# Expert gates copied to 64 partitions straight from one SBUF partition, with one semaphore per pair of experts

### What does this kernel compute?

```python
# per image: tokens of a 56x56 picture with 64 channels, plus one class token
t = unfold3x3(x)                                  # 9 neighbours of each pixel
h = (t * sigmoid(relu(t @ W1 + b1) @ W2 + b2)) @ W3 + b3
h = concat([cls_tok, h])
h = h + attn_block(layernorm(h))                  # rmsnorm, linear attention, a second rmsnorm
f = layernorm(h)
logits = softmax(relu(f @ router_w1 + router_b1) @ router_w2 + router_b2)
top_w, top_i = top_k(logits, 2);  w = softmax(top_w)         # 2 of 6 experts
h1 = relu(f @ expert_w1 + expert_b1);  h2 = relu(h1 @ expert_w2 + expert_b2)
out = h + sum_k w_k * (h2 @ expert_w3 + expert_b3)[top_i_k]
```

### What was edited?

For steps 1 to 4 the store of the twelve gate rows to DRAM and the two loads that copied them to 64 partitions are gone. In their place SyncE issues, for each of the three pairs of experts, four DMAs; each reads one row, which is one SBUF partition, 64 times with a step of zero and writes it to 64 partitions of `gate_sp`. The gate multiply waits for its own pair's four DMAs instead of for all of the step, and ScalarE's next write of `gates_c` waits for all twelve. The fixed lists of all engines and the tables of PSUM banks are ordered anew (the same calls, but for three of the four single filler products at the end: 3, 13, 18, 21 become 2, 7, 18); those parts are cut below to a sample.

```diff
-GATE_LOADS = 2
+GATE_LOADS = 4
...
-        gate_saved = [sem(f"gate_saved{k}") for k in range(2)]
-        gate_loaded = [sem(f"gate_loaded{k}") for k in range(2)]
+        gate_loaded = [[sem(f"gate_loaded{k}_{ep}") for ep in range(E // 2)] for k in range(2)]
...
-            def save_gates(f):
-
+            def spread_gates(f, ep):
                 nt, tw, n = size(f)
-                sp.wait_ge(gatesc_set, f)
-                if f > 2:
-                    sp.wait_ge(gate_loaded[f % 2], 16 * GATE_LOADS * ((f - 1) // 2))
-                for img in range(2):
-                    sp.dma_start(gates_d[f % 2][E * img:E * img + E, 0:n],
-                                 gates_c[f % 2][64 * img:64 * img + E, 0:n]).then_inc(gate_saved[f % 2], 16)
-
-            def spread_gates(f):
-                nt, tw, n = size(f)
-                sp.wait_ge(gate_saved[f % 2], 32 * ((f + 1) // 2))
-                if f > 2:
+                if ep == 0:
+                    sp.wait_ge(gatesc_set, f)
+                if f > 2 and ep == 0:
                     sp.wait_ge(gh_set, E * (f - 2))
-                if f == 2:
-
+                if f == 2 and ep == 0:
                     sp.wait_ge(setup_w2_low, 2)
                     sp.wait_ge(ew1_low_set, 1)
                 for top in range(2):
-                    rows = gates_d[f % 2][top:2 * E:2, 0:n]
-                    sp.dma_start(gate_sp[f % 2][half(top), :, 0:n],
-                                 rows.unsqueeze(0).to_broadcast([C, E, n])).then_inc(gate_loaded[f % 2], 16)
+                    for img in range(2):
+                        row = 64 * img + 2 * ep + top
+                        gates = gates_c[f % 2][row:row + 1, 0:n]
+                        sp.dma_start(gate_sp[f % 2][half(top), ep + E // 2 * img, 0:n],
+                                     gates.unsqueeze(1).to_broadcast([1, C, n])).then_inc(gate_loaded[f % 2][ep], 16)
...
-            load_flat(8); load_tall(8); save_gates(1); spread_gates(1); save_gates(2); spread_gates(2); store_out(1)
-            save_gates(3); spread_gates(3); save_gates(4); spread_gates(4); store_out(2); store_out(4); store_out(3)
-            store_out(5); store_out(6); store_out(7); store_out(8)
+            load_tall(8); load_flat(8); spread_gates(1, 0); spread_gates(1, 1); spread_gates(1, 2); spread_gates(2, 0)
+            spread_gates(2, 1); store_out(1); spread_gates(2, 2); spread_gates(3, 0); spread_gates(3, 1)
+            spread_gates(3, 2); spread_gates(4, 0); spread_gates(4, 1); store_out(2); spread_gates(4, 2); store_out(3)
+            store_out(5); store_out(4); store_out(6); store_out(7); store_out(8)
...
                 if f > 2:
-                    act.wait_ge(gate_saved[f % 2], 32 * ((f - 1) // 2))
+                    for ep in range(E // 2):
+                        act.wait_ge(gate_loaded[f % 2][ep], 16 * GATE_LOADS * ((f - 1) // 2))
...
-                    dve.wait_ge(gate_loaded[f % 2], 16 * GATE_LOADS * ((f + 1) // 2))
+                    dve.wait_ge(gate_loaded[f % 2][j // 2], 16 * GATE_LOADS * ((f + 1) // 2))
...
-            residual(6); result(3); mean_sq_b(6); inverses(8); q_scaled(7); variance_b(5); out_sum(3); rms_normed(6)
-            gate_hidden(4, 0); gate_hidden(4, 1); normed_b(5); gate_hidden(4, 2); gate_hidden(4, 3); sum_v(6)
+            residual(6); q_scaled(7); inverses(8); mean_sq_b(6); result(3); variance_b(5); gate_hidden(4, 0)
+            gate_hidden(4, 1); out_sum(3); rms_normed(6); normed_b(5); gate_hidden(4, 2); gate_hidden(4, 3); sum_v(6)
```

More of the change, by code:

```diff
@@ L130 @@
 SETUP_B2 = 1
[L133 removed]
+W1_B = (0, 0, 0, 2, 6, 6, 0, 4)
 W2_B = (
@@ new lines @@
+W3_B = (6, 6, 6, 0, 0, 4, 2, 6)
+XT_B = (4, 6, 3, 0, 6, 6, 0, 0)
+U_B = (4, 4, 1, 5, 1, 7, 2, 6)
+Q_B = (4, 2, 2, 4, 6, 6, 4, 4)
+KV_B = ((0, 5), (5, 4), (3, 5), (7, 5), (1, 0), (4, 7), (0, 1), (6, 3))
+KVO_B = (2, 1, 4, 7, 1, 2, 1, 3)
+KVJ_B = (7, 3)
+WO_B = (3, 7, 7, 4, 1, 2, 0, 5)
+Y_B = (0, 1, 0, 1, 6, 2, 3, 1)
+RT_B = (1, 4, 7, 7, 1, 6, 0, 4)
+LG_B = (0, 4, 7, 4, 2, 4, 5, 4)
+GT_B = (3, 3, 2, 5, 5, 0, 5, 2)
+H1_B = (
+    (0, 4, 2, 3, 0, 2),
+    (2, 1, 2, 5, 4, 5),
+    (1, 6, 1, 0, 2, 3),
+    (4, 1, 4, 6, 5, 4),
+    (3, 0, 6, 1, 2, 5),
+    (7, 0, 1, 3, 0, 7),
+    (3, 6, 1, 3, 5, 4),
+    (4, 0, 2, 1, 0, 4),
@@ L165 @@
 )
 H2_B = (
[L167 to L174, removed]
-)
-EO_B = (5, 3, 5, 7, 5, 6, 1, 0)
-OUT_B = (5, 3, 0, 2, 1, 2, 4, 1)
+    (5, 6, 4, 3, 1, 6),
+    (3, 2, 3, 7, 4, 5),
+    (5, 7, 0, 2, 0, 3),
+    (1, 0, 7, 1, 4, 5),
+    (0, 3, 2, 6, 4, 5),
+    (6, 1, 7, 4, 0, 2),
+    (6, 0, 1, 7, 6, 5),
+    (6, 7, 5, 4, 6, 3),
+)
+EO_B = (4, 0, 7, 7, 2, 7, 3, 7)
@@ L178 @@
+OUT_B = (4, 1, 6, 7, 7, 3, 2, 6)
 SP_B = (
[L179 to L182, removed]
-)
[L184 to L188, removed]
+    (7, 6, 2, 4, 1, 7),
+    (0, 2, 3, 5, 1, 5),
+    (1, 7, 5, 2, 4, 3),
+    (4, 5, 3, 2, 0, 1),
+)
+FILL_B = (0, 0, 5, 0, 0, 0, 0, 6, 0, 0, 0, 0, 0, 0, 0, 0, 0, 0, 7, 0, 0, 0, 0, 0)
@@ L191, in build @@
+KVW_B = (7, 6)
+DEN_B = (7, 2, 6, 3, 7, 7, 6, 3)
+DT_B = (3, 2, 2, 6, 0, 0, 6, 1)
+INV_B = (3, 3, 6, 3, 4, 3, 0, 1)
 def build(nc, x, pack, raw_weights, gates_d, out):
@@ new lines, in _ @@
+            pe.wait_ge(nq_set, 1); pe.wait_ge(qf_set, 1); w2(3, 0); w2(3, 1); w1(4, 2); w1(4, 3)
+            pe.wait_ge(th_set, 20); w2(3, 2); pe.wait_ge(th_set, 22); kv_prod(1); w2(3, 3)
+            pe.wait_ge(th_set, 23); w2(3, 4); pe.wait_ge(th_set, 24); channels_u(2); w1(4, 4)
+            pe.wait_ge(th_set, 26); w3(3, 0); w3(3, 1); w3(3, 2); w3(3, 3); w3(3, 4); pe.wait_ge(u_set, 2); w2(4, 0)
+            pe.wait_ge(v_set, 1); pe.wait_ge(kf_set, 1); w2(4, 1); pe.wait_ge(h_set, 3); w2(4, 2)
@@ new lines, in _ @@
+            pe.wait_ge(v_set, 3); pe.wait_ge(kf_set, 3); kv_prod(3)
+            pe.wait_ge(sqa_set, 4); pe.wait_ge(kf_set, 4); w2(5, 1); pe.wait_ge(th_set, 37); kv_outer(2); w1(6, 2)
+            w1(6, 3); pe.wait_ge(th_set, 39); pe.wait_ge(kvsum_set, 2); w2(5, 2); w1(6, 4)
+            pe.wait_ge(v_set, 5); pe.wait_ge(kf_set, 5); q_prod(3); pe.wait_ge(th_set, 41); w3(5, 0); w3(5, 1)
+            pe.wait_ge(h1_set, 6); w2(5, 3); w2(5, 4); pe.wait_ge(kf_set, 6); channels_u(4)
+            pe.wait_ge(th_set, 43); pe.wait_ge(qf_set, 3); w2(6, 0); pe.wait_ge(th_set, 44); w2(6, 1)
@@ new lines, in _ @@
+            pe.wait_ge(th_set, 45); kv_prod(4); pe.wait_ge(th_set, 46); kv_outer(3); w3(5, 2); w3(5, 3)
+            pe.wait_ge(th_set, 49); pe.wait_ge(kvsum_set, 3); w2(6, 2); w2(6, 3); w3(5, 4)
+            pe.wait_ge(kf_set, 8); pe.wait_ge(th_set, 50); q_prod(4); kv_outer(4); pe.wait_ge(h_set, 5); w1(7, 0)
+            kv_join(0); tokens_a(5); den_prod(1); pe.wait_ge(th_set, 53); den_prod(2); w1(7, 1); w1(7, 2); w1(7, 3)
+            den_tokens(1); pe.wait_ge(sqa_set, 5); den_prod(3); kv_wo(0); w1(7, 4)
@@ new lines, in _ @@
+            pe.wait_ge(inv_set, 1); inv_channels(1); den_tokens(2); pe.wait_ge(qf_set, 4); w3(6, 0)
+            pe.wait_ge(qs_set, 1); out_proj(1); pe.wait_ge(h1_high_set, 7); w2(6, 4); channels_u(5)
+            pe.wait_ge(h2_set, 1); inv_channels(2); den_tokens(3); w2(7, 0); pe.wait_ge(th_set, 54); kv_prod(5)
+            pe.wait_ge(qs_set, 2); w2(7, 1); w3(6, 1); pe.wait_ge(th_set, 56); out_proj(2); inv_channels(3)
+            pe.wait_ge(th_set, 57); den_prod(4); w3(6, 2); w3(6, 3); pe.wait_ge(qs_set, 3); den_tokens(4); w2(7, 2)
@@ new lines, in _ @@
+            pe.wait_ge(th_set, 58); pe.wait_ge(kf_set, 9); w2(7, 3); w3(6, 4); pe.wait_ge(th_set, 59); out_proj(3)
+            pe.wait_ge(th_set, 60); inv_channels(4); pe.wait_ge(inv_set, 4); tokens_a(6)
+            pe.wait_ge(th_set, 61); w2(7, 4); pe.wait_ge(kf_set, 10); channels_y(1); w1(8, 0); w1(8, 1)
+            pe.wait_ge(th_set, 62); pe.wait_ge(qs_set, 4); w3(7, 0); w1(8, 2); w1(8, 3)
+            pe.wait_ge(th_set, 63); router(1); w1(8, 4); pe.wait_ge(h2_set, 3); pe.wait_ge(sqa_set, 6); q_prod(5)
@@ new lines, in _ @@
+            pe.wait_ge(y_high_set, 1); pe.wait_ge(y_low_set, 1); logits(1); kv_outer(5); w3(7, 1); w3(7, 2); w3(7, 3)
+            w3(7, 4); pe.wait_ge(h1_high_set, 8); expert_h1(1, 0); pe.wait_ge(kvsum_set, 5); w2(8, 0)
+            pe.wait_ge(h_set, 7); expert_h1(1, 1); pe.wait_ge(f1_set, 1); tokens_a(7)
+            pe.wait_ge(f1_set, 2); out_proj(4); pe.wait_ge(th_set, 64); channels_y(2); gates_channels(1)
+            pe.wait_ge(xt_set, 7); expert_h1(1, 2); pe.wait_ge(h2_set, 4); router(2); expert_h2(1, 0); channels_u(6)
@@ new lines, in _ @@
+            logits(2); pe.wait_ge(y_low_set, 2); pe.wait_ge(f1_set, 5); w2(8, 1)
+            pe.wait_ge(gate_step, 21); kv_prod(6); pe.wait_ge(f1_set, 6); expert_h1(2, 0)
+            pe.wait_ge(th_set, 67); pe.wait_ge(bias_low_set, 1); w2(8, 2)
+            pe.wait_ge(th_set, 68); pe.wait_ge(kf_set, 11); expert_h2(1, 1); pe.wait_ge(th_set, 69); channels_y(3)
+            pe.wait_ge(f1_set, 7); pe.wait_ge(gh_set, 1); expert_h1(2, 1)
```

(143 more changed lines are left out.)

281 lines of the change are left out of this document (43 added, 238 removed), and 12 rows, old and new, of the table W2_B.

### Where does the old version spend its time?

How to read it: one execution, slowest core, us unless ns; L and a number is a source line. 1 busy time by engine, 2 the same in 40 slices (tenths; PEclk the granted TensorE clock), 3 DMA queues, 4 the chain that set the end, 5 groups by cost and what they waited for, 6 DMA issues and landing times.

```text
span 225.1 us, 5999 instructions; the slowest of 8 cores (222.1 to 225.1 us)
## 1 busy us (share of the span) xinstructions
PE 211.6 (94%) x2090; PEld 141.3 (63%) x2090; DVE 165.6 (74%) x458; ACT 152.5 (68%) x361; POOL 101.9 (45%) x85
## 2 busy tenths in 40 slices
PE   7999999999999999999986897999997899999995
PEld 5777776787777767787864474556454464555443
DVE  0365717466277657899988998698997999997963
ACT  3257549692999866887897595846472859678650
POOL 0103125227232248799858456702796937141000
PEclk9999999999999999999999999999999999999999
DMA  6980650060600600300006067056092011010102
GB/s 158 253 257 18 221 213 6 10 218 10 217 0 3 223 6 1 125 0 4 3 5 123 7 115 153 4 122 129 16 223 52 1 40 45 0 44 3 41 3 63
DMA packets 8690, 17.64 MB, mean 78 GB/s; under 512 B 804, under 2 KB 6484, under 8 KB 8660
## 3 DMA queue, kind: packets, MB, share of 16 engines
q1 hardware_dynamic: 8660, 17.26, 28.8%
HBM read 15.57 MB, written 1.68 MB: 77 GB/s over the span
## 4 chain that ended last, share of the span: by engine, by line
PE 67%; DMA 12%; DVE 9%; issue 6%; ACT 2%; SPq 1%; POOL 1%; DVEq 0%; ACTq 0%; POOLq 0%
PE ps L473 11%; PE ps L500 8%; PE ps L523 8%; DMA gate_sp<-gates_d 7%; PE ps L742 5%; PE ps L722 5%; PE ps L708 4%; PE ps L560 3%; PE ps L543 2%; DVE gh L1600 2%; DMA x_tile<-x_rows 2%; PE ps L732 2%; PE ps L508 2%; PE ps L652 2%; PE ps L585 2%
## 5 line engine op out<-in xcount | busy, mean ns | idle before, releaser
L1301 DVE SCALAR_TENSOR_TENSOR gated<-th,x_tile 128x448 f32<-128x448 f32 (+1 forms) x72 | 38.4, 566 | 11.2 <-ACT th L896 7.5
L896 ACT ACTIVATE th<-ps,b_half 128x448 f32<-128x448 f32 (+1 forms) x72 | 38.5, 599 | 7.4 <-PE ps L500 5.4
L1600 DVE SCALAR_TENSOR_TENSOR gh<-ps,eb_neg,gate_sp 128x448 f32<-128x448 f32 (+1 forms) x48 | 28.6, 619 | 5.6 <-DMA gate_sp<-gates_d 2.6
L1114 ACT ACTIVATE f<-ps,packed 128x448 f32<-128x448 f32 (+1 forms) x48 | 26.5, 589 | 7.5 <-PE ps L722 3.9
L473 PE MATMUL ps<-x_tile,packed 128*64 128x224 f32 (+1 forms) x256 | 25.3, 345 | 0.6 <-DMA packed<-pack 0.4
L523 PE MATMUL ps<-gated,packed 128*64 128x224 f32 (+1 forms) x256 | 24.2, 333 | 1.4 <-DVE gated L1301 1.2
L722 PE MATMUL ps<-f,packed 64*64 64x448 f32 (+1 forms) x192 | 20.2, 509 | 3.3 <-ACT th L896 1.5
L1194 POOL TENSOR_TENSOR h_low<-h,h_high 128x448 fp32r<-128x448 f32 (+1 forms) x8 | 8.4, 1046 | 32.9 <-ACT h_high L884 16.6
L473 PEld LDWEIGHTS ps<-x_tile,packed 128*64 128x64 f32 x256 | 17.4, 144 | 6.0 <-DMA packed<-pack 1.0
L742 PE MATMUL ps<-gh,packed 128*64 128x448 f32 (+1 forms) x96 | 20.1, 513 | 0.9 <-DVE gh L1600 0.8
L523 PEld LDWEIGHTS ps<-gated,packed 128*64 128x64 f32 x256 | 16.1, 136 | 7.7 <-DVE gated L1301 1.6
(11 more groups left out here) (172 smaller groups left out, 507.2 us busy)
## 6 DMA issues: line engine op xcount, KB each, us to landing
x_tile<-x_rows SPq DMA_DIRECT2D x6, 672.0 KB, 6.5
gate_sp<-gates_d SPq DMA_DIRECT2D x6, 672.0 KB, 8.6
x_tile<-x_rows SPq DMA_DIRECT2D x6, 560.0 KB, 5.2
x_tile<-x_rows SPq DMA_DIRECT2D x4, 336.0 KB, 5.0
out<-out_t SPq DMA_DIRECT2D x12, 112.0 KB
gate_sp<-gates_d SPq DMA_DIRECT2D x2, 339.0 KB, 5.3
packed<-pack SPq DMA_DIRECT2D x1, 662.0 KB, 10.3
gate_sp<-raw_weights SPq DMA_DIRECT2D x1, 224.0 KB, 5.6
```

What stands on the lines that cost most here:

```text
L896: act.activation(th[g % TH_SLOTS][:, 0:n], bank(W2_B[s - 1][u], n), ACT.Tanh, bias=b2_half[:, u // 2:u // 2 + 1], scale=0.5).then_inc(th_s ...
L1114: act.activation(f1[k % 4][:, 0:n], bank(H1_B[f - 1][j], n), ACT.Relu, bias=cst("eb1")[:, j // 2:j // 2 + 1]).then_inc(f1_set, 1)
L1301: dve.scalar_tensor_tensor(by_tile(gated[g % GATED_SLOTS][:, 0:n]), by_tile(th[g % TH_SLOTS][:, 0:n]), 1.0, x_view(s, u), ALU.add, ALU.mul ...
L1600: dve.scalar_tensor_tensor(gh[k % 4][:, 0:n], bank(H2_B[f - 1][j], n), eb2_neg[:, j:j + 1], gate_sp[f % 2][:, j % 2 * (E // 2) + j // 2, 0 ...
```

### What were the times without the change?

| what | before |
|---|---|
| time, median of 3 runs (range) | 227.5 us (227.18 to 230.72) |
| profiled execution, its time | 226.93 us |
| its span on the slowest core | 225.1 us |
| TensorE busy | 211.6 us, 94% |
| VectorE busy | 165.6 us, 74% |
| ScalarE busy | 152.5 us, 68% |
| share of `gate_sp<-gates_d` in the chain that ended last | 7% |
| VectorE idle before the gate multiply, ended by `gate_sp<-gates_d` | 2.6 us |

### What happened to the run time?

Run time went up by 19.9%.

The changed kernel takes 273.0 us (median of 4 runs, 272.58 to 274.31) against 227.6 us before (median of 4 runs); the ratio is 1.199, with a 95% interval of 1.193 to 1.205. The profiled span is 270.7 us, 45.6 us longer than before.

The account below looks back on a forecast made before the run. Queued gate DMAs bound the kernel: from 115.1 us, 13 + 3 x 26 us end at 206 us; 50 us more make a 256 us span; 1.8 us over the span, less a few us won back, gives 254 us, range 224.5 to 320.

Parts of the forecast that it names:

- the direction: Whole kernel: slower by over 2% at chance 0.60, within 2% 0.22, faster by over 2% 0.18.
- the cause: Gate DMAs of steps 1 to 4: reads from few partitions no longer fit between the steps, so the DMAs queue.
- The rate: Gate DMA reads: 53 GB/s, middle by ratio of 14 and 200 GB/s; a full step 26 us, step 1 13 us.
- What can be gained at most: VectorE's wait for gate loads: it stood still only 2.6 us, so a quicker way gives back about that at most.
- where the queue ends: Gate DMAs of steps 1 to 4: from 115.1 us, 13 + 3 x 26 us end at 206 us.
- the few us won back: Whole kernel: work done meanwhile wins back a few us, leaving about 254 us from a span of 256 us.
- 50 us follow: After step 4's gates: VectorE used them until about 175.2 us before, 50 us before the end; so the span becomes 256 us.
- the 91 us forecast: Gate DMAs of all four steps, run on end: 13 + 3 x 26 us, from 115.1 to 206 us.
- Step 3's gates, forecast at 144.5 us: Gates ready times, taken from the kernel before: 127.15, 144.48 and 157.69 us, too close for steps of 26 us.

### Why was the prediction right about the direction and the cause, and short on the size?

**The main cause.** Each gate DMA reads one SBUF partition 64 times, and the few partitions that are read at a time feed these DMAs at only 58 GB/s, where the loads from DRAM ran at about 200 GB/s. The changed kernel took 273.0 us; with the same DMAs, semaphores and lists, but each DMA reading 64 partitions once, it took 227.9 us, 1.0001 times the kernel before. All of the 45 us hangs on what the DMAs read. The kernel was slower because they queue up and VectorE waits for their copies, as forecast.

**The rate: close, and by luck.** The prediction put 53 GB/s between two bounds, 14 and 200 GB/s, which is a wide bracket whose middle happened to lie near the truth. The runs give the reason for the number: with all rows on partitions 0 to 5 and 32 to 37, in place of 0 to 5 and 64 to 69, it fell to 26.7 GB/s (one issue every 4.3 us) and the kernel took 342.9 us. The Trainium skill's page "SBUF — State Buffer", section "Door 1: The DMA port swizzle", puts partitions 0 to 3 and 32 to 35 behind one port, 64 to 67 behind another, and measures 27.6 GB/s for one port. These runs agree: 26.7 GB/s where the DMAs in flight read behind one port, 58 GB/s where they alternate between two.

**What can be gained at most: borne out, in the new lists.** The prediction held that a quicker way can give back only about the 2.6 us for which VectorE stood still. With copies that landed in 2.3 us the kernel took 227.9 us: nothing measurable came back. Copies as quick as that in the old lists were not run.

**The steps that failed: where the queue ends, and the few us won back.** It was forecast that the gate DMAs run on end from 115.1 to 206 us, that 50 us follow, and that a few us are won back meanwhile: 254 us, 19 us too few. The queue did run nearly on end. From the first issue at 117.8 us to the last landing at 218.1 us the DMAs moved:

```profile
DMA packets 4611, 5.50 MB, mean 55 GB/s; under 512 B 864, under 2 KB 4602, under 8 KB 4602
```

That is close to the 58 GB/s of a full queue, which stood empty only for some 2 us, near 134 us. The gates, 42 full DMAs' worth at 1.98 us, make 83 us of these 100 us, even less than the 91 us forecast. What the sum left out is the rest of SyncE's one list. The output stores of steps 1 and 2 stand among the gate DMAs and took 8.2 us to issue in the same queue, and SyncE waited 7 us in all for the gates of steps 2 and 3. With a start 2.7 us later than forecast, the queue ended 12 us late. The other 7 us lie behind it: 52.6 us from the last landing to the end, instead of 50, and no few us won back. (The 50 us were read from the last but one gate multiply of step 4; the last one started 48.6 us before the end.)

The start times of the four writes of the gates, the last gate multiply of step 4 and the end of the span show how lateness grows from step to step (us):

| | before | changed | 64 partitions read once |
|---|---|---|---|
| gates of step 1 written | 114.4 | 117.4 | 117.1 |
| gates of step 2 written | 126.6 | 133.3 | 129.7 |
| gates of step 3 written | 143.9 | 161.6 | 148.0 |
| gates of step 4 written | 157.1 | 182.3 | 158.9 |
| last gate multiply of step 4 starts | 176.5 | 218.8 | 174.5 |
| end of the span | 225.1 | 270.7 | 225.7 |

The forecast took the times at which gates are ready from the kernel before, but late copies make the next gates late too. In VectorE's fixed list parts of the next step's gate computation stand behind this step's gate multiplies, and the other engines' lists pass the wait on. Step 3's gates, forecast at 144.5 us, show it: VectorE had finished its part at 150.2 us, but ScalarE wrote them only at 161.6 us, as calls ahead of that in its list waited for TensorE, which stood still until a gate multiply of step 2 at 155.0 us. For the end this counted little, since SyncE was itself behind: it waited only 2.3 us for step 3's gates, and step 4's, written at 182.3 us, were there before it had issued the last DMA of step 3. The slow reads set the pace, and the late gates followed it.

**Nothing was won back.** Between the start of step 4's last gate multiply and the end lie 51.9 us, where it was 48.6. TensorE's granted clock, 1.00 before, was 0.70 on the mean of 220 to 235 us, after stretches at 125 to 220 us in which TensorE stood idle for 26 of 95 us; its whole busy time rose from 211.6 to 234.7 us for nearly the same instructions (2088 and 2090). The lower clock isn't what makes this last part longer: with 64 partitions read once, in the same lists and at a granted clock of 1.00, it took 51.2 us. So most of the 3 us stand there without the waits and the lower clock too; whether work done ahead during the waits and the lower clock offset each other was not separated. Nor was how much of the 45 us the clock made by itself.

**What the prediction left out: the new lists.** They have no term in its sum. With the store and the loads through DRAM put back into them the kernel took 244.0 us, 16 us more than before. They suit copies that come soon: VectorE idled 10.6 to 19.8 us, by core, before its gate multiplies when the copies came by way of DRAM, 2.9 us when they came in 2.3 us, and 5.6 us in the old lists with the copies by way of DRAM. With the old lists and the new reads the kernel took 266.2 us in its one run: of the 45 us, the slow reads cost some 37 us in the old lists, and the new lists add the rest, most of it by a first gate DMA 2.5 us later and one more output store (4.2 us) ahead of the last ones.

### What carries over to other kernels?

Before a DMA reads the same SBUF rows many times, count which partitions feed it at any one time, not the bytes it writes: here two groups of partitions gave 58 GB/s, one gave 27, and with 64 partitions read once a DMA was issued every 0.6 us. When one list of DMAs sets the pace, add up everything that stands in it and not only the transfers that were changed: the output stores among the gate DMAs cost 8.2 us here, and waits for gates that were themselves held up by late copies 7 us. A list ordered for a faster transfer is a debt if the transfer isn't faster: it cost 16 us with the old one.
